# Two-layer cross-attention on one core: value projections between the first tile's maxima, low halves of three weights on GpSimd, the last weight and two stores moved back

## The diff under test

Some of VectorE's work in the head, the low halves of Wq, Wv and Wo, go to GpSimd. Since GpSimd only subtracts, ScalarE first scales these weights in place in float32 and then rounds them, eight operations a weight in place of four. The value projections of batches 1 to 3, of the rest rows and of layer 1 are cut up and put between the maxima of tile 0; the filler matmul ahead of each of these maxima goes. The small key weight and the copy `CTr` stand later in VectorE's list. The load of w2 and its split, the stores of layer 1's keys and values, and the load of the residual rows come behind the first stacked queries; w2's split stands between steps 1 and 2. The fillers ahead of the first scores become 34, those ahead of the first queries 6.

```diff
-PRE_ACT = Steps(nums("ch{}", C) + by_chunks("wk") + nums("sq{}", B + 1) + ["small_k"] + by_chunks("wq") + ["kh0", "kh1", "kh2", "small_v"]
-                + by_chunks("wv") + ["kh3", "small_q", "small_o", "k1h0", "k1h1"] + by_chunks("wo") + ["ve0", "ve1"] + by_chunks("w1") + ["ve2"] + by_chunks("w2") + ["ve3"])
-PRE_POOL = Steps(nums("cl{}", C) + ["r", "ve"])
+PRE_ACT = Steps(nums("ch{}", C) + by_chunks("wk") + nums("sq{}", B + 1) + by_chunks("wq_f", "wq") + ["kh0", "small_k", "kh1", "kh2", "small_v"]
+                + by_chunks("wv_f", "wv") + ["kh3", "small_q", "small_o", "k1h0", "k1h1", "ve0"] + by_chunks("wo_f", "wo", "w1")
+                + ["ve1", "ve2", "ve3"] + by_chunks("w2"))
+PRE_POOL = Steps(nums("cl{}", C) + ["r", "ve"] + by_chunks("wq", "wv", "wo"))
...
-        stage = {"wk": ybuf, "wv": ybuf, "wq": XT, "wo": context, "w1": XT, "w2": ybuf}
+        stage = {"wk": ybuf, "wv": ybuf, "wq": XT, "wo": context, "w1": XT, "w2": XT}
...
-            sp.wait_ge(pre_dve, PRE_DVE.upto(0, "wq3"))
+            sp.wait_ge(pre_pool, PRE_POOL.upto(0, "wq3"))
             load_weight("w1")
...
             load_xt(0)
-            sp.wait_ge(pre_act, PRE_ACT.upto(0, "small_o"))
-            sp.wait_ge(pre_dve, PRE_DVE.upto(0, "small_o"))
-            keep_x(0)
-            load_weight("w2")
             sp.wait_ge(stacks_out, 16 * 4)
             load_keys0(0)
             sp.wait_ge(pre_pe, PRE_PE.upto(0, "vvr"))
             for n in range(3):
                 stack0(0, n)
-            store_values1()
-            store_keys1()
             stack_max0(0)
             sp.wait_ge(values_out, 16 * (B + 1))
             load_values0(0)
+            store_values1()
+            store_keys1()
             sp.wait_ge(values1_out, 16 * (B + 1))
             sp.wait_ge(keys1_out, 16)
             load_image1(0)
             sp.wait_ge(keys_rest_out, 16)
+            sp.wait_ge(pre_act, PRE_ACT.upto(0, "small_o"))
+            sp.wait_ge(pre_dve, PRE_DVE.upto(0, "small_o"))
+            keep_x(0)
+            sp.wait_ge(pre_act, PRE_ACT.upto(0, f"w1{C - 1}"))
+            sp.wait_ge(pre_dve, PRE_DVE.upto(0, f"w1{C - 1}"))
+            load_weight("w2")
             step(1, 0, None)
...
+            def weight_lo(n):
+                dst = BIG[n][2]
+                for c in range(C):
+                    pool.wait_ge(pre_act, PRE_ACT.upto(0, f"{n}{c}"))
+                    pool.tensor_tensor(dst(1, c), stage[n][:, c, :], dst(0, c), ALU.subtract).then_inc(pre_pool, 1)
...
-            step(0, None, None)
+            norm_x(0)
+            weight_lo("wq")
+            for n in range(4):
+                x_lo(0, n)
+            for n in ("wv", "wo"):
+                weight_lo(n)
             pool.wait_ge(late_in, 48)
             step(1, 0, None)
             step(2, 1, 0)
...
+            def weight_scaled_hi(n):
+                _, g, dst = BIG[n]
+                act.wait_ge(weight_in[n], 16)
+                for c in range(C):
+                    act.activation(stage[n][:, c, :], stage[n][:, c, :], ACT.Copy,
+                                   scale=WS if g is None else g[:, c:c + 1]).then_inc(pre_act, 1)
+                for c in range(C):
+                    act.wait_ge(pre_act, PRE_ACT.upto(0, f"{n}_f{c}"))
+                    act.activation(dst(0, c), stage[n][:, c, :], ACT.Copy).then_inc(pre_act, 1)
...
-            small_hi("small_k")
-            weight_hi("wq")
+            weight_scaled_hi("wq")
             key_hi(0)
             for c in range(C):
                 x_hi(0, c)
+            small_hi("small_k")
             key_hi(1)
             key_hi(2)
             small_hi("small_v")
-            weight_hi("wv")
+            weight_scaled_hi("wv")
             key_hi(3)
             small_hi("small_q")
             small_hi("small_o")
...
-            weight_hi("wo")
             value_rows(0)
+            weight_scaled_hi("wo")
+            weight_hi("w1")
             value_rows(1)
-            weight_hi("w1")
             q_hi(0, 2)
             value_rows(2)
-            weight_hi("w2")
             q_hi(0, 3)
...
             act.wait_ge(keys1_out, 16)
+            weight_hi("w2")
             step(2, 1, 0)
...
-            small_lo("small_k")
-            dve.wait_ge(pre_pool, PRE_POOL.upto(0, f"cl{C - 1}"))
-            for q in range(2):
-                ins = dve.tensor_copy(CTr[:, q, :, :].rearrange("p c (b k) -> p c b k", b=B),
-                                      CT[:, q, :, :].rearrange("p c (b k) -> p c b k", b=B)[:, :, :, REST:SK])
-            ins.then_inc(pre_dve, 1)
             done("rm")
             done("cntr")
             key_chain(0)
                 x_normed(0, c)
             key_lo(0)
             key_chain(1)
-            weight_lo("wq", 0, 2)
+            small_lo("small_k")
             key_lo(1)
             key_chain(2)
-            weight_lo("wq", 2, 4)
             key_lo(2)
             key_chain(3)
             small_lo("small_v")
                                          pairs[2][:, :, 0:UNIT].rearrange("p h (b k) -> p h b k", b=2), par[:, a:a + 1],
                                          K1s[:, :, 0, a, :].rearrange("p (h b) k -> p h b k", h=2),
                                          ALU.mult, ALU.subtract).then_inc(pre_dve, 1)
+            q_lo(0, 0)
+            q_lo(0, 1)
+            dve.wait_ge(pre_pool, PRE_POOL.upto(0, f"cl{C - 1}"))
+            for q in range(2):
+                ins = dve.tensor_copy(CTr[:, q, :, :].rearrange("p c (b k) -> p c b k", b=B),
+                                      CT[:, q, :, :].rearrange("p c (b k) -> p c b k", b=B)[:, :, :, REST:SK])
+            ins.then_inc(pre_dve, 1)
             dve.wait_ge(pre_pool, PRE_POOL.upto(0, "ve"))
             dve.tensor_copy(VE[:, :, D:D + 3 * 33 + 1:33], mcol[:, :].unsqueeze(2).to_broadcast([P, B, 4])).then_inc(pre_dve, 1)
             dve.tensor_tensor(VE[:, :, D + P:D + P + 4], mrem[:, :].unsqueeze(2).to_broadcast([P, B, 4]),
                               quad[:, :].unsqueeze(1).to_broadcast([P, B, 4]), ALU.mult).then_inc(pre_dve, 1)
-            weight_lo("wv")
             small_lo("small_q")
             small_lo("small_o")
-            q_lo(0, 0)
-            q_lo(0, 1)
-            weight_lo("wo")
...
+            for n in range(8):
+                maxima(0, n)
             weight_lo("w1")
             q_lo(0, 2)
-            maxima(0, 8)
...
-            weight_lo("w2")
...
+            for n in range(16, 24):
+                maxima(0, n)
             rest_rows()
+            for n in range(24, 32):
+                maxima(0, n)
             value_rows1()
+            dve.wait_ge(pre_pool, PRE_POOL.upto(0, f"wo{C - 1}"))
             dve.wait_ge(late_in, 48)
             step(1, 0, None)
             dve.wait_ge(values1_out, 16 * (B + 1))
+            weight_lo("w2")
             step(2, 1, 0)
...
-            def values_of(b):
+            def values_of(b, k):
                 bank = psum[(6, 7, 2, 3)[b]]
+                if k == 0 and b in (0, 2):
+                    dve_done(f"kt{2 + b // 2}")
                 if b == 0:
-                    dve_done("wv3")
-                if b == 2:
-                    dve_done("kt3")
-                split_matmul(bank[:, :], lambda p, c: CT[:, p, c, b * SK:b * SK + KM], lambda q, c: WKV[:, 1, q, c, :],
-                             C).then_inc(pre_pe, 1)
-
-            def values_of_rest():
-                dve_done("k1l1")
-                split_matmul(psum[4][:, :], lambda p, c: CTr[:, p, c, :], lambda q, c: WKV[:, 1, q, c, :], C).then_inc(pre_pe, 1)
-
-            def values_of_layer1():
-                for b in range(B):
-                    ins = split_matmul(psum[5][:, b * P:(b + 1) * P], lambda p, c: CT[:, p, c, b * SK:b * SK + KM],
-                                       lambda q, c: WKV1[:, 1, q, c, :], C)
-                ins.then_inc(pre_pe, 1)
+                    pe.wait_ge(pre_pool, PRE_POOL.upto(0, f"wv{k}"))
+                ins = split_chunk(bank[:, :], lambda p, c: CT[:, p, c, b * SK:b * SK + KM], lambda q, c: WKV[:, 1, q, c, :], k, C)
+                if k == C - 1:
+                    ins.then_inc(pre_pe, 1)
+
+            def values_of_rest(k):
+                if k == 0:
+                    dve_done("ct")
+                ins = split_chunk(psum[4][:, :], lambda p, c: CTr[:, p, c, :], lambda q, c: WKV[:, 1, q, c, :], k, C)
+                if k == C - 1:
+                    ins.then_inc(pre_pe, 1)
+
+            def values_of_layer1(b):
+                ins = split_matmul(psum[5][:, b * P:(b + 1) * P], lambda p, c: CT[:, p, c, b * SK:b * SK + KM],
+                                   lambda q, c: WKV1[:, 1, q, c, :], C)
+                if b == B - 1:
+                    ins.then_inc(pre_pe, 1)
+
+            def values_of_layer1_rest():
                 act_done("ve0")
                 split_matmul(psum[6][:, 0:P], lambda p, c: CTr[:, p, c, :], lambda q, c: WKV1[:, 1, q, c, :], C).then_inc(pre_pe, 1)
...
```

(62 more changed lines are left out.)

## The program it belongs to

```python
# layer 0: x (4, 2048, 512), context (4, 154, 512), 16 heads of 32
q_norm = rmsnorm(query, g_q); c_norm = rmsnorm(context, g_c)
Q, K, V = heads(q_norm @ Wq), heads(c_norm @ Wk), heads(c_norm @ Wv)
attn = softmax(where(mask, Q @ K.T * hd**-0.5, -inf))
x = rmsnorm(query + merge(attn @ V) @ Wo, g_out)
# layer 1: 8 heads of 16, K and V from the raw context
Qh, Kh, Vh = x @ W_q, ctx @ W_k, ctx @ W_v
X = x + merge(softmax(Qh @ Kh.T / 4) @ Vh) @ W_o
out = relu(X @ w1.T + b1) @ w2.T + b2 + X
```

## Where the time went without the edit

| | |
|---|---|
| median of 3 runs | 1494.7 us (1492.25 to 1495.23) |
| the profiled execution's own time, its span | 1495.35 us, 1493.6 us |
| PE / DVE / ACT / POOL busy share | 95% / 69% / 44% / 20% |
| granted TensorE clock, mean | 0.987 |
| PE busy in 44 to 55, 55 to 62, 62 to 87 us | 5.11 of 11, 6.93 of 7, 23.41 of 25 us |
| PE busy in 87 to 97, 97 to 104, 104 to 118 us | 7.14 of 10, 4.45 of 7, 13.02 of 14 us |
| granted clock in the same six stretches | 0.85, 0.76, 1.00, 1.00, 1.00, 0.63 |
| PE busy in 200 to 300 us (in the loop) | 98.56 of 100 us |

### Profiler output for the unedited kernel

The page is one execution under the profiler, slowest core; times in us unless marked ns, Lnnn a source line. Parts: engine busy times, 40 slices in busy tenths (PEclk is TensorE's granted clock), DMA queues, the critical chain, the costliest instruction groups (busy, mean ns, idle before and its releaser), DMA issues.

```text
span 1493.6 us, 26005 instructions
## 1 busy us (share of the span) xinstructions
PE 1416.5 (95%) x8048; PEld 569.7 (38%) x8048; DVE 1024.1 (69%) x1961; ACT 656.0 (44%) x1301; POOL 302.7 (20%) x303
## 2 busy tenths in 40 slices
PE   5789899999999999999999999999999999998988
PEld 4332334343343434343343434343443434342333
DVE  6735477786868676786868676776868676775644
ACT  4433443536354543536354543526354544525322
POOL 5002121222221121222222121212222121210201
PEclk9998899999999999999999999999999999999999
DMA  9760405041150505041240505041240505031000
GB/s 304 162 182 1 127 12 149 19 116 55 58 127 17 155 11 154 12 125 45 74 112 16 155 11 155 11 128 42 88 101 14 154 11 155 11 70 40 8 32 29
DMA packets 95106, 121.22 MB, mean 81 GB/s; under 512 B 18528, under 2 KB 55904, under 8 KB 95072
## 3 DMA queue, kind: packets, MB, share of 16 engines
q1 hardware_dynamic: 93200, 119.07, 28.4%
q10 hardware_dynamic: 1872, 1.72, 0.4%
HBM read 66.67 MB, written 22.22 MB: 60 GB/s over the span
## 4 chain that ended last, share of the span: by engine, by line
PE 74%; DVE 12%; issue 6%; ACT 5%; DMA 1%; SPq 1%; ACTq 0%; DVEq 0%; POOL 0%
PE pair L1447 42%; PE pair L1545 5%; PE pair L1601 4%; PE pair L1585 3%; PE pair L1589 3%; PE pair L1571 3%; PE pair L1641 2%; DVE XH L1152 2%; PE pair L1676 2%; PE pair L1680 2%; DVE mx L1050 2%; ACT Pr L759 1%; PE pair L1660 1%; PE pair L1460 1%; PE pair L1620 1%
## 5 line engine op out<-in xcount | busy, mean ns | idle before, releaser
L1447 PE MATMUL pair<-XH,W 128*128 128x512 f16 x1536 | 360.1, 379 | 2.2 <-DVE XH L1152 1.6
L1050 DVE TENSOR_REDUCE mx<-pair 128x2 f32<-128x308 f32 x512 | 227.2, 470 | 109.9 <-PE pair L1545 109.2
L1447 PEld LDWEIGHTS pair<-XH,W 128*128 128x128 f16 x1536 | 148.6, 98 | 161.5 <-DVE XH L1158 3.7
L1447 PE MATMUL pair<-AT,WQ 128*128 128x512 f16 x768 | 192.8, 379 | 1.0 <-DVE WQ L985 0.7
L1447 PE MATMUL pair<-WO,AO 128*128 128x512 f16 x768 | 187.2, 381 | 3.5 <-POOL AO L648 3.4
L751 ACT ACTIVATE Pr<-pair 128x512 f32<-128x512 f32 x256 | 143.6, 604 | 69.8 <-PE pair L1571 68.0
L648 POOL TENSOR_TENSOR AO<-ybuf,AO 128x512 f16<-128x512 f32 x64 | 87.0, 1370 | 336.1 <-ACT AO L765 336.1
L1115 DVE TENSOR_REDUCE mx<-pair 128x2 f32<-128x308 f32 x256 | 116.0, 476 | 51.7 <-PE pair L1641 50.8
L1545 PE MATMUL pair<-img,Qs 128*128 128x308 f16 x512 | 126.8, 298 | 8.0 <-DVE mx L1050 5.8
L652 POOL TENSOR_TENSOR ry<-msy,mhalf 128x1 f32<-128x1 f32 x64 | 42.4, 672 | 417.3 <-DVE msy L1091 417.3
L798 ACT ACTIVATE Pr<-pair 128x512 f32<-128x512 f32 x160 | 88.6, 595 | 74.6 <-PE pair L1665 66.5
(11 more groups left out here) (173 smaller groups left out, 1973.3 us busy)
## 6 DMA issues: line engine op xcount, KB each, us to landing
Qst<-Qs SPq DMA_DIRECT2D x192, 128.0 KB, 10.0
xin<-x SPq DMA_DIRECT2D x16, 1024.0 KB, 8.0
xt_in<-xt SPq DMA_DIRECT2D x16, 1024.0 KB, 10.5
xres<-x SPq DMA_DIRECT2D x16, 1024.0 KB, 5.3
out<-outb SPq DMA_DIRECT2D x64, 256.0 KB, 2.0
Q1st<-Q1s SPq DMA_DIRECT2D x192, 32.0 KB, 1.8
img<-stacks_d SPq DMA_DIRECT2D x12, 154.0 KB, 9.9
values_d<-Pr ACTq DMA_DIRECT2D x1, 1344.0 KB, 5.4
```

What stands on the lines that cost most here:

```text
L1050: dve.tensor_reduce(mx[:, s, 4 * m + 2 * half:4 * m + 2 * half + 2], ring_f[bank_f(f"m{n}")][:, 0:UNIT].rearrange("p (h k) -> p h k", h=2) ...
L1447: ins = pe.matmul(dst, lhs(p, c), rhs(q, c), start=c == 0 and n == 0, stop=c == chunks - 1 and n == len(PASSES) - 1)
```

## A guess before measuring

It took the head up to the first scores as bound by TensorE's string of queries, value projections and maxima, with VectorE's low halves behind it; 12 + 7 - 3 - 2 = 14 us gained gave 1480.5 us, range 1474 to 1488.

## Measured

Change in run time: -0.79%.

The changed kernel takes 1481.92 us (median of 5 runs, 1480.15 to 1485.71) against 1494.7 us before. The ratio is 0.9921 with a 95% interval of 0.9903 to 0.9939: 11.8 us less by the ratio, 9 to 14.5 us by the interval. The profiled execution took 1480.86 us, its span is 1479.1 us (before 1493.6 us); so the two traces differ by 14.5 us, 2.7 us more than the ratio says.

A forecast was written before the change was run, and what follows sets the result against it.

The forecast's parts named there:

- The start of the row: Head, up to the first maxima: queries near 38.5 us, first maxima near 50 us instead of 62, 12 us gained.
- The row: First tile's maxima: TensorE's waits on VectorE largely disappear, from the seventeenth maximum TensorE is the limit; 6 to 8 us gained.
- The end: From the end of the maxima to the scores: 10 us instead of 7, stacked queries' stores exposed; 3 us lost.
- The clock: From the end of the maxima to the scores: a lower clock after idle stretches, 2 us lost.
- The last weight between two steps: Between two steps, where VectorE and ScalarE idle: the last weight's work falls there and changes nothing.
- The way to the other side: Head: late low halves, half-clock projections, row ending as before, exposed issues adding 4 us: 1499 us; slower by over 0.2%: 0.03.

## Review

### Why the prediction came out right, and where its steps did not

The kernel was predicted at 1480.5 us (14 us gained) and measured 1481.92 us (11.8 us gained by the ratio of 0.9921). The total was hit, in part by luck: two of its four terms were not. The start of the first tile's maxima was put 6.4 us too high and the clock, by the traces, 6.2 us too low, and these errors cancelled.

**The main cause.** The 32 maxima of the first tile end 11.85 us earlier (their transposition at 85.32 instead of 97.17 us), and the stores of layer 1's keys and values no longer stand in SyncE's queue ahead of the transfer of the maxima's row, for which the first scores wait. The stores' part is shown by runs. Their move alone, made to the kernel before, gave 3.9 us (ratio 0.9974, interval 0.9962 to 0.9986), a third of the gain. With the stores alone put back in the changed kernel the whole gain was gone (0.9991, interval 0.9975 to 1.0006).

The other two thirds are read from the traces. Against the kernel with only the stores moved, the maxima begin 5.9 us earlier (56.55 instead of 62.42 us) and take 6.3 us less, but from their transposition to the scores it takes 4.5 us more (8.44 instead of 3.98 us). That is 7.7 us, and the timed runs differ by 7.9 us. So the projections between the maxima, which shorten the row by 6.3 us, are worth some 2 us in the end, since the issues of the stacked queries now follow the row in the open; the earlier start is worth more. With the projections put back in blocks and a filler ahead of each maximum the kernel was 0.39% or 5.8 us slower (ratio to before 0.9960). That run makes the projections' place look dearer than it is: the maxima's row was issued at 92.02 us, and the 34 fillers held TensorE until 99.12 us. With few fillers the scores could have begun some 1 us later than in the changed kernel, by an estimate that no run tests. The low halves on GpSimd gave nothing: with all of them back on VectorE the ratio was 0.9920, with Wq's alone 0.9913.

**The start of the row: 12 us predicted, 5.6 us found, and by another way.** The prediction let the queries begin at 38.5 us, since GpSimd takes Wq's 2.8 us and the small key weight, `small_k`, leaves the start of the key chain, VectorE's operations that make each batch's keys. They began at 45.56 us, later than before (43.75). This step failed because it priced GpSimd's work as free for VectorE. While GpSimd subtracted Wq's halves, four VectorE operations with two operands in SBUF took 4.81 us in place of 1.25 us; with Wq back on VectorE they took 1.25 us and the queries began at 41.59 us. The Trainium skill, SBUF — State Buffer, section "Who interferes with whom", says that a VectorE instruction with two SBUF inputs contends with a GpSimd instruction that reads SBUF, over a shared port pair that is an exclusive lock. The trace agrees: these four took 1240 to 1270 ns each, about the length of one of GpSimd's (4.73 us for four, 1180 ns each), and the shortest of the same operations 366 ns.

The second thing it missed is what sets the row's start. That is not the queries: whether they began at 41.59 or 45.56 us, TensorE waited for the keys, stored at 50.3 us and loaded back, and made the first maximum at 56.5 us. With one projection more ahead of the row it began at 56.39 us, so the projection taken from there gave nothing at the start either. The keys themselves were stored later than before (50.38 against 49.04 us), as the stretched operations used up what the chain's earlier start gave. What went is another wait: before, TensorE stood still for 5.96 us until VectorE had Wv's low halves (55.0 us) and then had two projections to do; GpSimd had these halves at 52.5 us, and the first projection followed the queries at once. With all halves on VectorE the start was as early by the other way: the key chain, which no longer waits for `small_k`, began at 22.71 us, and Wv's halves were done at 51.4 us. With `small_k` ahead of it again it began at 26.58 us, and the row's transposition came 4.1 us later; the timed difference of 0.15% is inside the intervals. No run takes the earlier start alone from the changed kernel.

**The row: 6 to 8 us predicted, 6.3 us found.** From the first to the last maximum 34.4 us before, 28.1 us after. From the seventeenth on each maximum carries projection work and TensorE is the limit, as predicted.

**The end: 3 us lost by the prediction, 2.0 us found.** The prediction let the issues of the stacked queries follow the row in the open. The last projection ended 1 us before the last maximum, the issues took 7.79 + 0.60 us behind it, and from the transposition to the scores it took 8.44 us instead of 6.43. This was the right mechanism, and the prediction named the order of the other stores. It put no price on that order, though: the 2.0 us are 4.5 us lost to the open issues less 2.5 us gained by the stores' move (6.43 to 3.98 us with that move alone). It was the costliest single edit, 0.70% or 10.5 us when undone. The six issues, 4.3 us, then stand ahead of the row's own with no maxima left to hide them; the trace shows 5.6 us of it up to the scores and 2.5 us behind them, at a granted clock of 0.50 in 98 to 104 us.

**The clock: 2 us lost by the prediction, 4.2 us gained in the traces.** The prediction expected a lower clock after idle stretches. By the traces the step failed in its sign. From the first scores to the first output projection it took 32.9 instead of 37.1 us, at a granted clock of 1.00 instead of 0.63 in 104 to 118 us. The 34 fillers leave no gap ahead of the scores. With 16 in the changed kernel TensorE idled 3.95 us, the clock fell to 0.68 and 0.75, and the ratio was 0.9955 against 0.9921, the intervals overlapping. But 28 fillers in the kernel before closed the gap, gained 4 us in that stretch of the trace and nothing in the timed runs (0.9998). With the stores alone moved there was no gap with 16 fillers either, and the clock was 1.00. How much of the measured gain is the clock's is left open.

**The last weight between two steps: nothing predicted, nothing to see in the traces.** From the first output projection to layer 1's first query in step 2 it took 47.3 us before and 47.0 us after; no run moves this weight alone.

**The way to the other side**, 1499 us by low halves that GpSimd makes late and a low clock among the projections, did not come. The low halves were in time: Wq's at 30.1 us, 15 us before the queries. The exposed issues were real, but the row ended 12 us earlier and not at its old time.

### What to carry to other kernels

When a stretch of work is made shorter, look at the queue that issues what follows it: transfers that the longer stretch hid now stand in the open, and those that nobody waits for belong behind the one that is waited for. Before work is moved from VectorE to GpSimd, ask whether VectorE stands in a chain at that moment; here its operations with two SBUF operands stretched to the length of GpSimd's (366 to 1270 ns), and the move cost as much as it freed. And before a term is added up, find the last wait of the stage: here queries 4 us earlier or later made no difference, as the keys' way through DRAM ended last. When one part is put back to price it, look whether a part that was fitted to the change, here 34 fillers in place of 16, now holds the kernel up by itself.

### What the runs showed of the hardware

A series of issues can take longer than any of its transfers. Twelve copies of 128 KB from SBUF to SBUF took 7.79 us of SyncE's queue, 0.65 us each, while each landed 2.4 us after its issue (median); the row of maxima behind them, 16 KB, took 0.60 us to issue. The Trainium skill, DMA: Bandwidth & Descriptors, section "Issuing engines are not separate DMA queues", calls the sequencer's time for initiating DMAs "usually small relative to the DMA itself". For one copy the trace agrees, 0.65 against 2.4 us; the scores waited for the sum of twelve. The mean busy share of the 16 DMA engines in these 7.8 us was 0.74, and whether quicker issues would have ended the stage sooner was not tried.

The clock also changes at places far from the change. Three of the ten profiled executions took 1310.1 us from layer 1's first query in step 2 to the end, all others 1305.4 to 1305.6 us. In 1300 to 1400 us these three had a granted clock of 0.95, the others 1.00; the fall lay mostly in 1360 to 1380 us (0.74 to 0.80), where the changed kernel had 1.00. A single execution's span should therefore be compared stretch by stretch and not as a whole.
